# Order of the FFN group loads, and the layout and buffering of turned LN2 tiles, in a one-layer transformer kernel

### Which function is being tuned?

```python
x = L0_attn_x                                   # (8, 4096, 1024) float32
h = layernorm(x)
q, k, v = h @ Wq.T, h @ Wk.T, h @ Wv.T
x = x + softmax(causal(q @ k.T / 32)) @ v       # one head of width 1024
h = layernorm(x)
logits = cosine(h, centroids) + h @ w_route.T   # 8 experts
gates = softmax over the two largest logits of a token, 0 for the others
y = sum over e of gates[e] * (gelu(h @ w1[e] + b1[e]) @ w2[e] + b2[e])
x = x + y
```

### What was edited?

The change has three parts. `load_group` and `load_gates` of the next group are put ahead of the present group's output stores in SyncE's order; for the first group, `load_group` goes from tile 28 to tile 27, and for the second from step 29 to step 28. `lnT` gets two buffers, with a semaphore for each one's stores. The scratch keeps each turned tile contiguous in a partition (2 KB instead of eight pieces of 256 bytes), so that `lt` has the layout (tile, kd, 128), and a `hidden` matmul reads its 512 columns as four runs of 128. To make room, the small per-token tiles are put into one allocation.

```diff
-        lt, _ = at("lt", [128, KD, 512], BF16, aA)
+        lt, _ = at("lt", [128, 4, KD, 128], BF16, aA)
...
-        lnT, _ = at("lnT", [128, D], BF16)
+        lnT = [at("lnT%d" % i, [128, D], BF16)[0] for i in range(2)]
...
+        sm, _ = at("small", [128, 152], F32)
...
-        d_ln = S("d_ln")
+        d_ln = [S("d_ln%d" % i) for i in range(2)]
...
                 for kd in range(KD):
-                    mm = pe.matmul(psC[:, (hk % 2) * 512:(hk % 2) * 512 + 512],
-                                   w1[:, kd, hc * 128:(hc + 1) * 128], lt[:, kd, :],
+                    mm = pe.matmul(psC[:, (hk % 2) * 512:(hk % 2) * 512 + 512].rearrange(
+                                       "p (tl c) -> p tl c", tl=4),
+                                   w1[:, kd, hc * 128:(hc + 1) * 128], lt[:, :, kd, :],
                                    start=(kd == 0), stop=(kd == KD - 1))
...
             def ln2_turned(n):
                 v.wait_ge(e_t2, n + 1)
-                if n >= 1:
-                    v.wait_ge(e_rt, n)
-                    v.wait_ge(d_ln, 16 * n)
-                v.tensor_copy(lnT[:], ptr[:]).then_inc(e_t2c, 1)
+                if n >= 2:
+                    v.wait_ge(e_rt, n - 1)
+                    v.wait_ge(d_ln[n % 2], 16 * (n // 2))
+                v.tensor_copy(lnT[n % 2][:], ptr[:]).then_inc(e_t2c, 1)
...
                 sp.dma_start(
-                    out=ln2t_scr[g].rearrange("p (kd c) -> p kd c", kd=KD)[
-                        :, :, tl * 128:(tl + 1) * 128],
-                    in_=lnT[:].rearrange("p (kd c) -> p kd c", kd=KD)).then_inc(d_ln, 16)
+                    out=ln2t_scr[g][:, tl * D:(tl + 1) * D],
+                    in_=lnT[n % 2][:]).then_inc(d_ln[n % 2], 16)
...
             def load_group(gx):
                 g = 7 - gx
-                sp.wait_ge(d_ln, 16 * (4 * gx + 4))
+                sp.wait_ge(d_ln[0], 16 * (2 * gx + 2))
+                sp.wait_ge(d_ln[1], 16 * (2 * gx + 2))
...
             for n in range(NT):
+                if n == 27:
+                    load_group(0)
                 if n + 3 < NT:
                     reload_x(n + 3)
                 store_x2(n)
...
                 if n == 28:
-                    load_group(0)
                     load_gates(0)
                     load_x2(0)
                     load_x2(1)
...
-                    if q == 29:
+                    if q == 28:
                         load_group(1)
                         load_gates(1)
...
             for gx in range(1, NG):
-                if gx >= 2:
-                    load_group(gx)
-                    load_gates(gx)
+                if gx + 1 < NG:
+                    load_group(gx + 1)
+                    load_gates(gx + 1)
                 for tl in range(4):
                     idx = 4 * gx + tl
                     store_out(idx)
```

More of the change, by code:

```diff
@@ L135, in build, with small @@
         gtm, _ = at("gtm", [128, 8, NEXP], BF16)
[L136 to L151, removed]
+        sm, _ = at("small", [128, 152], F32)
+        taken = [0]
+        def small(w):
+            taken[0] += w
+            return sm[:, taken[0] - w:taken[0]]
+        bn = [small(12) for i in range(2)]
+        mv = [small(2) for i in range(4)]
+        vv = [small(2) for i in range(4)]
+        lv = [small(2) for i in range(4)]
+        rs = [small(2) for i in range(4)]
+        nm = [small(1) for i in range(4)]
+        rr = [small(1) for i in range(4)]
+        cr = small(1)
+        rt16 = small(16)
+        logit = [small(8) for i in range(2)]
+        top8 = [small(8) for i in range(2)]
+        negm = [small(1) for i in range(2)]
+        expl = [small(8) for i in range(2)]
+        gated = [small(8) for i in range(2)]
+        gsum = [small(1) for i in range(2)]
+        grec = [small(1) for i in range(2)]
         cst, _ = at("cst", [NEXP, 4], F32)
@@ L317, in route @@
                 for kd in range(KD):
-                    mm = pe.matmul(prl, lnT[:, kd * 128:(kd + 1) * 128],
+                    mm = pe.matmul(prl, lnT[n % 2][:, kd * 128:(kd + 1) * 128],
                                    cw[:, kd * 16:kd * 16 + 16],
@@ L832, in load_group @@
                     sp.wait_ge(e_h, 32 * gx)
-                sp.dma_start(out=lt[:], in_=ln2t_scr[g].rearrange("p (kd c) -> p kd c", kd=KD)
+                sp.dma_start(out=lt[:], in_=ln2t_scr[g].rearrange("p (tl kd c) -> p tl kd c", tl=4, kd=KD)
                              ).then_inc(d_lt, 16)
```

### What did one profiled run look like?

One profiled execution on the slowest core, in us unless ns is written; L12 is line 12 of the kernel. 1 busy time (PEld: TensorE's weight loads), 2 busy tenths in 40 slices (PEclk: granted clock), 3 DMA queues, 4 the chain that ended last, 5 costly groups with the idle time before them and its releaser, 6 DMA issues.

```text
span 1844.3 us, 23218 instructions; the slowest of 8 cores (1818.9 to 1844.3 us)
## 1 busy us (share of the span) xinstructions
PE 1697.5 (92%) x8864; PEld 826.8 (45%) x8864; DVE 412.0 (22%) x1134; ACT 368.6 (20%) x678; POOL 93.8 (5%) x90
## 2 busy tenths in 40 slices
PE   4999999999999999939999979979979799799799
PEld 2544456465656555414444434434434344344343
DVE  4624002031223233423222112011111021120120
ACT  1333321312121212112203003012021030130220
POOL 2312000010001011110000000000000000000000
PEclk9999999999999999767899989989989899899899
DMA  9723003142344374485130120120210301201101
GB/s 199 187 63 104 1 13 75 29 88 73 68 93 89 76 158 91 123 183 119 54 96 23 46 92 1 58 80 1 72 66 24 114 1 46 92 1 69 69 1 69
DMA packets 75164, 133.91 MB, mean 73 GB/s; under 512 B 37016, under 2 KB 45336, under 8 KB 73008
## 3 DMA queue, kind: packets, MB, share of 16 engines
q1 hardware_dynamic: 59344, 109.34, 18.7%
q0 software_dynamic: 15712, 23.09, 8.6%
HBM read 113.49 MB, written 42.01 MB: 84 GB/s over the span
## 4 chain that ended last, share of the span: by engine, by line
PE 86%; DMA 10%; DVE 2%; issue 1%; POOL 1%; SPq 0%; DVEq 0%; ACT 0%; POOLq 0%; ACTq 0%
PE psC L354 25%; PE psA L374 12%; PE psB L374 12%; PE psC L282 9%; DMA ln2t_scr<-lnT 4%; PE psB L282 4%; PE psA L307 3%; PE psA L306 3%; PE psB L308 3%; DMA lt<-ln2t_scr 3%; PE psC L268 3%; PE psB L229 3%; PE psA L229 3%; PE psC L252 1%; DMA wv_s<-wvT 1%; PE psB L268 1%
## 5 line engine op out<-in xcount | busy, mean ns | idle before, releaser
L354 PE MATMUL psC<-lt,w 128*128 128x512 bf16 x2048 | 466.7, 392 | 92.0 <-DMA lt<-ln2t_scr 92.0
L354 PEld LDWEIGHTS psC<-lt,w 128*128 128x128 bf16 x2048 | 205.1, 100 | 352.2 <-issue 147.1
L689 ACT ACTIVATE hT<-psC,b1s 128x512 bf16<-128x512 f32 x256 | 175.9, 687 | 744.5 <-PE psC L354 744.5
L374 PE MATMUL psA<-w,hT 128*128 128x512 bf16 x1024 | 225.4, 381 | 0.0
L374 PE MATMUL psB<-w,hT 128*128 128x512 bf16 x1024 | 224.1, 379 | 0.0
L563 DVE TENSOR_TENSOR hT<-hT,gbc 128x512 bf16<-128x512 bf16 x256 | 108.9, 425 | 437.8 <-ACT hT L689 416.2
L282 PE MATMUL psC<-qb,xT 128*128 128x512 bf16 (+3 forms) x768 | 166.1, 370 | 0.0
L306 PE MATMUL psA<-vK,pT 128*128 128x344 bf16 x528 | 164.6, 312 | 0.0
L307 PE MATMUL psA<-vK,pT 128*128 128x344 bf16 x528 | 164.6, 312 | 0.0
L308 PE MATMUL psB<-vK,pT 128*128 128x337 bf16 x528 | 163.5, 310 | 0.0
L374 PEld LDWEIGHTS psA<-w,hT 128*128 128x128 bf16 x1024 | 99.7, 98 | 122.1 <-issue 7.4
(11 more groups left out here) (83 smaller groups left out, 993.3 us busy)
## 6 DMA issues: line engine op xcount, KB each, us to landing
xb<-x SPq DMA_DIRECT2D x64, 512.0 KB, 5.1
x_scr<-xb SPq DMA_DIRECT2D x32, 512.0 KB, 7.7
xo<-x_scr SPq DMA_DIRECT2D x32, 512.0 KB, 3.3
out<-xo SPq DMA_DIRECT2D x32, 512.0 KB, 2.6
w<-w1s POOLq DMA_DIRECT2D x8, 1024.0 KB, 25.2
ln2t_scr<-lnT SPq DMA_DIRECT2D x32, 256.0 KB, 5.5
w<-w2s POOLq DMA_DIRECT2D x8, 1024.0 KB, 15.0
lt<-ln2t_scr SPq DMA_DIRECT2D x8, 1024.0 KB, 6.7
```

Source lines behind the costliest of these rows:

```text
L354: mm = pe.matmul(psC[:, (hk % 2) * 512:(hk % 2) * 512 + 512], w1[:, kd, hc * 128:(hc + 1) * 128], lt[:, kd, :], start=(kd == 0), stop=(kd ...
L374: pe.matmul(pv[tl % 2][:, half * 512:(half + 1) * 512], lhs, w2[:, hc, half * 512:(half + 1) * 512], start=(p == 0), stop=False)
L689: s.activation(hT[:, hc, :], psC[:, (hk % 2) * 512:(hk % 2) * 512 + 512], AF.Gelu, bias=b1s[:, hc:hc + 1]).then_inc(e_ge, 1)
```

### How long did it take before?

| | before |
|---|---|
| median of 3 runs | 1830.61 us (1829.58 to 1846.06) |
| profiled execution, time | 1845.8 us |
| profiled execution, span of its slowest core | 1844.3 us |
| spans of the 8 cores | 1818.9 to 1844.3 us |
| TensorE busy | 1697.5 us, 92% |
| VectorE / ScalarE / GpSimd busy | 22% / 20% / 5% |
| mean granted TensorE clock of the 8 cores | 0.950 to 0.967 |
| DMA packets, of them under 512 B | 75164, 37016 |

### What happened to the run time?

The kernel now needs 5.5% less time.

The changed kernel takes 1734.0 us (median) against 1830.1 us for the kernel before: a ratio of 0.9453, with a 95% interval from 0.9404 to 0.9502, or 96 us less.

What follows compares the result with a forecast made beforehand. TensorE, busy for 92% of the span, was taken to bound the kernel; 71.5 + 10 + 10 + 20, about 112 us of waits and slow restarts, would go, so 1830.6 becomes 1719 us, between 1700 and 1748.

Steps and rivals of the forecast that it cites:

- the first group's wait: First hidden block's wait for turned LN2 tiles before the first group: 20.5 us, to go only in part, about 10 kept.
- The six gaps: TensorE's waits for turned LN2 tiles before the other six groups' first hidden blocks: 71.5 us together, 11.9 each, all to go.
- the slow restarts: 256 hidden matmuls take 57.12 us after a gap against 55.36 without: some 1.7 us six times, 10 us to win.
- The gate transposes' wait: TensorE's wait at the gate transposes, 24.1 us in four, traced to the single turned tile's store: 20 us to go.
- new wait for the gates: Before the first group: gate broadcast still issued after the next tile's store, VectorE gating ahead of a residual; about 10 us.
- The rival: 2048 hidden matmuls: three further operand runs add 108 ns each, 221 us in all, about 1940 us; chance of slower 0.03.

### Why was the prediction right, and where it was mis-sized?

The prediction was 1719 us in a range from 1700 to 1748; the kernel took 1734.0. The direction, the main cause and the range held; one term of the sum, the first group's wait, had the wrong sign.

**The main cause of the outcome is the place of the next group's loads (turned tiles and gates) in SyncE's order.** With that alone changed, the kernel before went from 1830.2 to 1748.4 us; with that alone put back, the changed kernel went from 1734.0 to 1817.1 us. That is 82 and 83 of the 96 us. Before, the load of the next group's tiles stood behind the present group's last output store, although its buffer had been free since the group's hidden blocks ended, some 63 us before the load was issued (1022.98 and 1085.81 us at the first boundary). TensorE therefore waited 11.6 to 12.3 us at each of six boundaries for an output tile, a store and a load in a row. With the loads ahead of the stores these six waits are gone.

**The six gaps (71.5 us) and the slow restarts (10 us): right.** The forecast for both was 81.5 us, and the order of the loop alone gave 82. The restart goes with the clock: with the old order put back the granted clock was 0.61 over a gap of 11 us, between TensorE's levels of 1.2 and 2.4 GHz, and the 256 hidden matmuls behind it took 57.8 us; with no gap they took 55.36 us in every group behind the first. The Trainium skill (TensorE: Matmul & The Clock Gate, section "Loop structure matters more than you think") calls it the bad loop when a long DMA wait stands between every matmul and the next, so that TensorE goes cold and the next matmul runs cold. The trace agrees, though the wait stands here only once in a group: 1.3 to 2.7 us were lost behind each gap, in the kernel before and with the old order put back.

**The gate transposes' wait (20 us of 24): right, and a little more.** All of it went. With the new loop order alone in the kernel before it was still 24.1 us, so another part of the change took it away: the second buffer for the turned tile or its 2 KB pieces, as far as the diff shows. Which of the two was not run apart. The traces speak for the buffer: the stores did not land sooner (median 6.9 us after, 5.5 before), but VectorE's copy into the turned tile no longer waits for them. Before it did, for 52.5 us up to 900 us (total us, times, longest us):

```profile
DVE lnT L529 <- DMA ln2t_scr<-lnT: 52.5, 6, 11.5
```

The time won was handed on in part to the waits behind: with the old order of the loop put back, all the rest of the change won 13 us against the kernel before, and not 24.

**The first group's wait (20.5 us, about 10 kept): this step was mis-sized, and its sign came out wrong.** The prediction had the load of the first group's tiles come one tile earlier and so hide, with some 10 us left as a new wait for the gates. On the slowest core of the changed kernel 18.6 us stayed for the tiles, and 15.8 us were added for the gates: 34.4 us where 10 were expected. That is 24 us too much hope, and with the 4 us that the transposes gave beyond their term it accounts for the distance between 1719 and 1734, to within some 5 us that stay unassigned.

The wait for the tiles was taken for gone, and it stayed. Without the transposes' wait TensorE reaches the first hidden block much earlier, on core 6 at 773 us instead of 803, and only 3 us behind the issue of the load at 770 us: the load was moved ahead, and its consumer moved ahead with it. And the load was slow. In the FFN it lands in 7.2 us (median), but at the end of attention the DMA engines are full, with a busy share of 1.04 over 30 us, and it took 21.4 us. The Trainium skill (DMA: Bandwidth & Descriptors, section "Issuing engines are not separate DMA queues") says that transfers issued from different engines run on the same 16 DMA engines and interleave. The trace agrees: from 740 to 830 us the queue of GpSimd's weight loads took 36.5% of the 16 engines' time and that of SyncE's transfers 41.1%, and when one weight load of 1 MB was issued 26 us later, behind the load of the tiles instead of ahead of it, that load landed in 11.6 to 15.2 us on the eight cores instead of 20.1 to 24.9.

The path of the wait for the gates was foreseen, and its size was not: 15.8 us instead of 10. The prediction knew the gate load to be issued behind the store of the next tile, and named its usual landing of 8.3 us. But ahead of it SyncE waited twice for the store of a residual tile, 16 us each where the median of these stores is 7.5, so that the gate load left at 801 us, 31 us behind the tiles' load, and then took 13.6 us to land. VectorE, which takes the gating first, was late with the residual that the next context needed. With the gate load moved right behind the tiles' load this wait was gone, the kernel took 1713.8 us, 20 us less, and the DMA engines were as full as ever. The wait is 15.8 of these 20 us; the rest fits the granted clock, which behind the wait had been 0.73 over 15 us and now was 1.00.

So the full DMA engines explain, in part, why the tiles came late, and the place in the order is enough to make or remove the wait for the gates. How much of the wait for the gates comes from the slow landing of the two stores ahead of them stays open: no run took traffic out of that stretch.

**The rival (four runs in the moving operand, up to 221 us): did not come.** The 256 hidden matmuls of a group take 55.36 us in the changed kernel with four runs of 128, and 55.36 us in the kernel before with only the order of the loop changed, where it is one run of 512. The price of a further run is nothing that these traces can show.

### What carries over to other kernels?

A wait that repeats once per group and ends with a load is often a matter of order: look at when the load's buffer came free, not at how long the load takes, and put its issue ahead of what waits for the end of the group. When a change takes a wait away ahead of a load, its consumer comes earlier too, so price the load by its landing time in that stretch, with its traffic, and check every other load that the same consumer needs. In a queue that issues in order, one wait for a landing store delays all that stands behind it; a load whose data and buffer are ready should stand ahead of such waits.

### What had not been expected of the hardware

The scratch stores went from pieces of 256 bytes to 2 KB, and the packets under 512 bytes from 37016 to 4248, but the DMA engines hardly had less to do: the queue that carries these stores was busy for 18.7% of 1844.3 us before and 19.6% of 1731.4 us after, 345 and 339 us of 16 engines, and the median landing of a store went from 5.5 to 6.9 us. That queue carries all of SyncE's transfers, 109 MB of which these stores are 8, so the pieces are not priced apart by it. But in a stretch of attention with 17 of the stores, from 310 to 700 us on core 6, the queues of SyncE and GpSimd together were no less busy either: 35.8% before and 36.4% after.
